# Semaphores of a finished stage: cleared between two barriers, or inside the next stage

## The chip, the cores and the metric

The kernel runs on one core of a Trainium2 chip. A core has five engines that run side by side, each with its own queue of instructions: TensorE (PE, with its weight loads as PEld), VectorE (DVE), ScalarE (ACT), GpSimd (POOL) and SyncE (SP), which here issues most of the transfers. They are kept in step by semaphores: an instruction adds to one when it is done, another waits until it has reached a count. The metric is the device time of one execution in microseconds (us), lower is better.

## The reference

Four layers of cross-attention and feed-forward work on `x` (4 x 256 x 256, fp32) and a context of 4 x 64 x 64. Each half layer normalises `x`, computes, and adds the result to `x`:

```python
x = x + L0_xattn(layernorm(x), ctx)   # plain attention, 16 heads, causal
x = x + L0_ffn(layernorm(x))          # 8 experts, the best one of them by softmax
x = x + L1_xattn(layernorm(x), ctx)   # latent attention with rope on queries and keys
x = x + L1_ffn(layernorm(x))          # ternary weights, silu(gate) * up, rms norm
x = x + L2_xattn(layernorm(x), ctx)   # latent attention, rope on the keys alone
x = x + L2_ffn(layernorm(x))          # shared expert + 1 of 8 routed experts
x = x + L3_xattn(layernorm(x), ctx)   # as L2
x = x + L3_ffn(layernorm(x))          # shared expert + 6 of 64 routed experts
```

## The kernel before

`program` strings seven blocks of work together: `layer0`; `roped_scores` and `attend_and_feed` for layer 1; then for each of layers 2 and 3 a `latent_layer` (attention) and a `routed_layer` (experts). Each is one `nc.Block()`: five instruction streams, one for each engine, written out by hand with waits. A block ends with a barrier: every engine drains, reports, and goes on only when all have reported. The profile gives that barrier the line of the block's first statement or of its `with`: L182 for `layer0`, L1449 for `roped_scores`, L1125 for `attend_and_feed`, L718 for `latent_layer`, L1795 for `routed_layer`.

Semaphores are taken by name through `Mem.sem`, which keeps a list of them in one `Semaphores` object. Layer 0 takes 62. Layer 1 takes 47 (23 in `roped_scores`, 24 in `attend_and_feed`). Layer 2 takes 79: 35 in `latent_layer`, 42 in `routed_layer`, `w_loaded` in `routed`, and `s_loaded` in `program`. Layer 3 takes its own in the same way. The numbers are used again, so a semaphore must be set to zero before another takes its place. That is what `recycle` does, three times: after `layer0`, ahead of layer 2, ahead of layer 3. It puts a barrier over all engines (L58), has SP clear each semaphore of the list one by one (L60), and puts a second barrier behind that (L61). It follows right on the barrier with which the block ended, and nothing else stands between them. Inside layer 1 and inside layers 2 and 3, between their two blocks, there is no `recycle`.

What opens the stage behind each `recycle`:

- `roped_scores`: SP issues four loads for group 1 (L1455, L1458, L1459, L1462) and then waits for pieces that PE makes before it issues those of group 2. ACT issues the feed-forward weights into `qw` (L1569 to L1572), and waits for the first of them. PE projects the first queries (L1497) from what layer 0 left.
- `latent_layer`: SP issues the loads of weight pairs 2 and 3 (`load_pair`, L709 and L710), and then waits for PE before it overwrites a pair that has been used. Pairs 0 and 1 were loaded a stage ahead (`load_pairs`), so PE starts on them at once (L765) and comes to pair 2 and 3 later.
- `routed_layer`: SP stores the normalised tokens (L1801). In layer 2 it then waits for the routing and for the shared expert (L1806, L1807) before it loads experts. In layer 3 it issues two loads of all experts (L1803, L1804) and then waits for the first tile of results, which it stores at L1831.

Of the kernel before, what the change touches and what calls it, by code (L numbers as in the profile page):

```python
# [35 lines left out]
class Chain:  # L36
# [3 lines left out]
    def __init__(self, eng):  # L40
        self.eng = eng
# [5 lines left out]
class Semaphores:  # L47


    def __init__(self, nc):  # L50
        self.nc, self.ctx, self.used = nc, ExitStack(), []

    def new(self, name):
        self.used.append(self.ctx.enter_context(self.nc.semaphore(name)))
        return self.used[-1]

    def recycle(self):
        self.nc.all_engine_barrier()  # L58
        for s in self.used:
            self.nc.sync.sem_clear(s)  # L60
        self.nc.all_engine_barrier()  # L61
        self.ctx.close()
        self.used = []


class Mem:


    sems = None
# [594 lines left out]
def latent_layer(nc, L, a, G, S, PV, xn, XT, val):  # L664
# [4 lines left out]
    with Mem(nc, f"lat{L}") as u:  # L669
# [29 lines left out]
        def slot(j):  # L699
            return G.pairs[:, j % 4, :] if j % 4 < 2 else more[:, j % 4 - 2, :]  # L700
# [7 lines left out]
        def load_pair(eng, j, sem):  # L708
            eng.dma_start(slot(j)[:, 0:C[5]], a[f"L{L}_wa"][j]).then_inc(sem, 16)  # L709
            eng.dma_start(slot(j)[DC * (j % 2):DC * (j % 2 + 1), C[5]:C[8]], a[f"L{L}_wb"][j]).then_inc(sem, 16)  # L710
# [7 lines left out]
        with nc.Block() as block:  # L718
            @block.sync
            def _(sp):  # L720
                load_pair(sp, 2, more_loaded[0])
                load_pair(sp, 3, more_loaded[1])
                for j in range(4, HP):
                    sp.wait_ge(m_made, (j - 4) // 2 + 1)
                    sp.wait_ge(kr_made, (j - 4) // 2 + 1)
                    sp.wait_ge(n_made, (j - 4) // 2 + 1)
                    load_pair(sp, j, G.pair_loaded[j % 4] if j % 4 < 2 else more_loaded[j % 4 - 2])
# [688 lines left out]
def roped_scores(nc, a, G, XT, SC, F, qw, begun):  # L1416
# [4 lines left out]
    with Mem(nc, "fold1") as u:  # L1421
# [27 lines left out]
        with nc.Block() as block:  # L1449
            @block.sync  # L1450
            def _(sp):
                for g in range(1, GROUPS):
                    if g > 1:
                        sp.wait_ge(piece_made, (g - 2) * PIECES + 4)
                    sp.dma_start(wa[:, CW[0]:CW[2]], a["L1_wa"][g, :, CW[0]:CW[2]]).then_inc(folds_loaded, 16)  # L1455
                    if g > 1:
                        sp.wait_ge(piece_made, (g - 2) * PIECES + 6)
                    sp.dma_start(wb[:], a["L1_wb"][g]).then_inc(kv_loaded, 16)  # L1458
                    sp.dma_start(wa[:, CW[2]:CW[4]], a["L1_wa"][g, :, CW[2]:CW[4]]).then_inc(kv_loaded, 16)  # L1459
                    if g > 1:  # L1460
                        sp.wait_ge(piece_made, (g - 2) * PIECES + 9)
                    sp.dma_start(wa[:, CW[4]:CW[5]], a["L1_wa"][g, :, CW[4]:CW[5]]).then_inc(qr_loaded, 16)  # L1462

            @block.tensor
            def _(pe):
# [200 lines left out]
def need(eng, sem, count):  # L1666

    if count > 0:
        eng.wait_ge(sem, count)


def routed_layer(nc, L, a, G, E, K, NTL, XT, xn, val, wa, wb, w_loaded, sw1, sw2, s_loaded, out=None):
# [19 lines left out]
    with Mem(nc, f"moe{L}") as u:  # L1692
# [94 lines left out]
        def load_experts(engine, half, n, into):  # L1787

            _, values = nc.values_load_multi_w_load_instructions(
                expert_row[0:1, half, n:n + 4], engines=[engine], min_val=0, max_val=E - 1,  # L1790
                skip_runtime_bounds_check_because="dispatch counts experts and keeps the smaller of that and E - 1")
            for i, v in enumerate(values):
                into[n + i] = v

        with nc.Block() as block:  # L1795
            @block.sync
            def _(sp):
                for t in range(NT):
                    if GLU:
                        sp.wait_ge(x_scaled, t + 1)  # L1800
                    sp.dma_start(xd[t * P:(t + 1) * P, :], xn[:, t, :]).then_inc(xd_stored, 16)  # L1801
                if not GLU:
                    sp.dma_start(wa[:].rearrange("p e c f -> p (e c f)"), a[f"L{L}_wa2"]).then_inc(w_loaded, 16)  # L1803
                    sp.dma_start(wb[:].rearrange("p e c o -> p (e c o)"), a[f"L{L}_wb2"]).then_inc(w_loaded, 16)  # L1804
                if GLU:
                    sp.wait_ge(rows_ready, 1)  # L1806
                    sp.wait_ge(s_made, SQ)  # L1807
                    seconds = {}

                def load_wa(n):  # L1810
                    if n % 4 == 0:
                        load_experts(mybir.EngineType.SP, 1, n, seconds)
                    need(sp, made, n - WR + 1)
                    sp.dma_start(wa_second[:, n % WR].rearrange("p c f -> p (c f)"),
                                 a[f"L{L}_wa2"].rearrange("p (e x) -> p e x", e=E)[:, bass.ds(seconds[n], 1), :].rearrange("p e x -> p (e x)")
                                 ).then_inc(wa_got[n % WR], 16)

                def load_wb(n):
                    need(sp, folded, n - WR + 1)
                    sp.dma_start(wb_second[:, n % WR].rearrange("p c o -> p (c o)"),  # L1820
                                 a[f"L{L}_wb2"].rearrange("p (e x) -> p e x", e=E)[:, bass.ds(seconds[n], 1), :].rearrange("p e x -> p (e x)")
                                 ).then_inc(wb_got[n % WR], 16)

                for i in range(-2, NTL):
                    if GLU and i + 2 < NTL:
                        load_wa(i + 2)
                    if GLU and 0 <= i + 1 < NTL:
                        load_wb(i + 1)
                    if i >= 0:
                        sp.wait_ge(y_kept, i + 1)  # L1830
                        sp.dma_start(ys[i * P:(i + 1) * P, :], y[:, i % YR, :]).then_inc(stored[i % YR], 16)  # L1831
                if out is not None:
                    for t in range(NT):
                        sp.wait_ge(added, (t + 1) * K)
                        sp.dma_start(out[t * P:(t + 1) * P, :], G.X[:, t, :]).then_inc(saved, 16)
                    sp.wait_ge(saved, 16 * NT)
# [453 lines left out]
def program(nc, a, out):  # L2290
    sems = Mem.sems = Semaphores(nc)
    G = Mem(nc, "g")
    with G:
# [15 lines left out]
        G.pairs = G.sb("pairs", [P, 2, 2048])  # L2309
        G.pair_loaded = [G.ctx.enter_context(nc.semaphore(f"pair_loaded{s}")) for s in range(2)]  # L2310
        G.pair_loads = 0

        def load_pairs(L):
            for p in range(2):
                nc.sync.dma_start(G.pairs[:, p, 0:1536], a[f"L{L}_wa"][p]).then_inc(G.pair_loaded[p], 16)
                nc.sync.dma_start(G.pairs[DC * p:DC * (p + 1), p, 1536:2048], a[f"L{L}_wb"][p]).then_inc(G.pair_loaded[p], 16)
# [13 lines left out]
        with Mem(nc, "L1q") as w:  # L2330
            XT = w.sb("XT", [P, KC, TOK])
            F = FirstFold(w, G)
            layer0(nc, a, G, XT, F)
            sems.recycle()
            qw = w.sb("qw", [P, 12, BANK])
            with Mem(nc, "L1a") as m:
                SC = m.sb("SC", [P, NT, NH, HL])
                roped_scores(nc, a, G, XT, SC, F, qw, 2)
                load_pairs(2)
                attend_and_feed(nc, G, SC, F.PV, XT, qw, 2)  # L2340
        for L, E in ((2, 8), (3, 64)):
            sems.recycle()
            with Mem(nc, f"L{L}w") as w:
                sw1 = w.sb("sw1", [P, 4, KC, 2, P] if L == 2 else [P, 4, KC, P])
                sw2 = w.sb("sw2", [P, 4, D])
                s_loaded = w.sem("s_loaded")
                XT = w.sb("XT", [P, KC, TOK])
                xn = w.sb("xn", [P, NT, D])
                val = w.sb("val", [P, NT, E])
                nc.scalar.dma_start(sw1[:], a[f"L{L}_sw1"]).then_inc(s_loaded, 16)  # L2350
                nc.scalar.dma_start(sw2[:], a[f"L{L}_sw2"]).then_inc(s_loaded, 16)
                with Mem(nc, f"L{L}a") as m:
                    S = m.sb("S", [P, KC, NB, NH, HL])
                    PV = m.sb("PV", [P, NB, HP, D])
                    latent_layer(nc, L, a, G, S, PV, xn, XT, val)
                if L == 2:
                    load_pairs(3)
                    routed(2, 8, 1, 12, XT, xn, val, [P, 8, KC, 1024], [P, 8, 4, D], sw1, sw2, s_loaded)
                else:
                    routed(3, 64, 6, 80, XT, xn, val, [P, 64, KC, P], [P, 64, 1, D], sw1, sw2, s_loaded, out)  # L2360
# [105 lines left out]
```

## Time and profile before

| what | value |
|---|---|
| time, median of 3 executions | 1147.66 us (1146.61 to 1147.79) |
| profiled execution, first to last instruction (span) | 1165.7 us |
| PE busy | 937.8 us, 80% |
| DVE busy | 597.4 us, 51% |
| ACT busy | 347.3 us, 30% |
| POOL busy | 338.1 us, 29% |
| data moved | 118.57 MB |

The three times are of executions without the profiler. The profile is of one more execution; its own time is known by its span alone. All positions below are microseconds from the start of that span. Semaphore, branch and transfer-issuing instructions do not count as busy, so SP has no busy time; its instructions are found by line or in the timeline of its queue (SPq).

### The profile page before, as it was taken

How to read it: one execution, taken by the hardware profiler on the slowest of the kernel's cores; microseconds unless marked ns; L12 is line 12 of the kernel's file. 1: busy time of each engine (PE TensorE's matmuls, PEld its weight loads, DVE VectorE, ACT ScalarE, POOL GpSimd, SP SyncE). 2: the span in 40 equal slices, each digit the busy share in tenths (PEclk: the TensorE clock that was granted, in tenths of full speed). 3: DMA queues.
4: the chain of work that ended last, by engine and by line, in shares of the span. 5: the costliest groups of instructions: out<-in, count | busy, mean ns of one | idle time of the engine just before them, and what ended most of it. 6: DMA issues, size and time to landing. Idle time of an engine off the chain costs nothing. (4 is left out here: it accounts for less than half of the span.)

```text
span 1165.7 us, 16034 instructions
## 1 busy us (share of the span) xinstructions
PE 937.8 (80%) x5306; PEld 590.0 (51%) x5306; DVE 597.4 (51%) x1292; ACT 347.3 (30%) x762; POOL 338.1 (29%) x410
## 2 busy tenths in 40 slices
PE   4799886999995889978998989956999857999600
PEld 2555433566553765655566544424567535666400
DVE  3877413667687712333774211122685663666633
ACT  2355451323422322212332312211333233444300
POOL 1145541212142410010142240021032115555276
PEclk9999997999997999987999989986999898999855
DMA  7000006110001000016000966835200683555343
GB/s 276 1 2 1 1 0 211 40 58 15 1 1 35 29 1 1 1 41 204 1 1 0 409 250 249 287 130 166 64 1 1 251 379 116 165 165 165 120 121 113
DMA packets 40496, 118.57 MB, mean 102 GB/s; under 512 B 7648, under 2 KB 25888, under 8 KB 37856
## 3 DMA queue, kind: packets, MB, share of 16 engines
q1 hardware_dynamic: 29024, 76.90, 18.6%
q0 software_dynamic: 7104, 19.41, 5.7%
q10 hardware_dynamic: 4288, 21.25, 4.6%
q8 instruction: 45, 0.74, 0.3%
q14 instruction: 35, 0.29, 0.1%
HBM read 102.32 MB, written 15.20 MB: 101 GB/s over the span
## 5 line engine op out<-in xcount | busy, mean ns | idle before, releaser
L1853 POOL DMA_INDIRECT g_pairs<-xd,moe_tok x80 | 76.4, 955 | 91.5 <-DVE moe_tok L2224 40.1
L1497 PE MATMUL fold_q_ps<-L1q_XT,L1q_M 128*128 128x512 f32 x192 | 94.1, 619 | 6.2 <-PEq L61 6.2
L1615 DVE TENSOR_TENSOR g_pairs<-fold_q_ps,L1q_tab 128x512 f32<-128x512 f32 x96 | 59.5, 683 | 31.1 <-PE fold_q_ps L1497 31.1
L1990 PE MATMUL moe_ps<-f_wb,moe_hT 128*64 x256 | 65.1, 384 | 6.8 <-ACT moe_hT L2103 5.2
L289 PE MATMUL L_u_ps<-L_wffn,L_fT 128*128 128x512 f32 x128 | 60.8, 610 | 0.0
L1157 PE MATMUL af_ps<-L1q_XT,L1q_qw 128*128 128x512 f32 x128 | 57.6, 593 | 0.0
L1497 PEld LDWEIGHTS fold_q_ps<-L1q_XT,L1q_M 128*128 128x128 f32 x192 | 35.4, 195 | 39.3 <-issue 38.9
L1859 POOL DMA_INDIRECT L3w_xn<-ys,moe_slot x48 | 45.5, 948 | 31.9 <-DMA ys<-g_pairs 17.5
L1261 DVE TENSOR_TENSOR af_hid<-af_sg,af_ps 128x512 f32<-128x512 f32 x16 | 11.0, 688 | 76.2 <-ACT af_sg L1205 76.2
L1656 POOL TENSOR_TENSOR fold_step<-fold_minus_q,fold_sc 128x512 bf16<-128x512 bf16 x12 | 13.9, 1155 | 121.7 <-DVE fold_minus_q L1637 121.7
L982 POOL TENSOR_TENSOR lat_E<-lat_E,lat_total 128x1024 f32<-128x1024 f32 x14 | 26.7, 1909 | 73.4 <-DVE lat_total L1022 73.4
L1990 PEld LDWEIGHTS moe_ps<-f_wb,moe_hT 128*64 128x64 f32 x256 | 32.4, 138 | 29.6 <-issue 20.3
L2233 DVE COPY g_pairs<-moe_ps 128x256 f32<-128x256 f32 x80 | 31.8, 421 | 28.2 <-PE moe_ps L1992 17.3
L1975 PE MATMUL moe_ps<-moe_wa_second,moe_xT 128*64 128x512 f32 x96 | 46.0, 624 | 0.0
L1972 PE MATMUL moe_ps<-f_wa,moe_xT 128*64 x96 | 46.0, 624 | 0.0
L1972 PE MATMUL moe_ps<-f_wa,g_pairs 128*64 x320 | 45.3, 286 | 0.1
L1975 PE MATMUL moe_ps<-L3w_XT,g_pairs 128*64 128x128 f32 x320 | 45.3, 286 | 0.0
L2285 DVE SCALAR_TENSOR_TENSOR g_X<-L3w_xn,moe_weight,g_X 128x256 f32<-128x256 f32 x48 | 23.2, 484 | 40.9 <-DMA L3w_xn<-ys,moe_slot 38.3
L1992 PE MATMUL moe_ps<-L3w_XT,moe_hT 128*64 128x256 f32 x160 | 43.3, 393 | 0.0
L109 POOL TENSOR_TENSOR lat_sm<-lat_sm,g_power 128x1 f32<-128x1 f32 x32 | 6.5, 203 | 119.5 <-DVE lat_sm L104 119.5
L1140 PE MATMUL af_ps<-L1q_PV,af_pT 128*128 128x256 f32 x128 | 34.1, 426 | 8.0 <-ACT af_pT L1217 6.6
L2252 DVE TENSOR_TENSOR moe_r<-moe_sg,moe_ps 128x512 f32<-128x512 f32 x12 | 8.3, 688 | 62.4 <-ACT moe_sg L2124 62.4
(384 smaller groups left out, 2266.9 us busy)
## 6 DMA issues: line engine op xcount, KB each, us to landing
moe_wa_second<-in_L_wa SPq DMA_DIRECT2D x12, 1024.0 KB, 4.9
ys<-g_pairs SPq DMA_DIRECT2D x80, 128.0 KB
g_pairs<-in_L_wa SPq DMA_DIRECT2D x8, 768.0 KB, 6.9
lat_more<-in_L_wa SPq DMA_DIRECT2D x8, 768.0 KB, 6.6
L2w_XT<-in_L_wb SPq DMA_DIRECT2D x12, 512.0 KB, 5.5
f_wb<-in_L_wb ACTq DMA_DIRECT2D x1, 4096.0 KB, 37.6
fold_wa<-in_L_wa SPq DMA_DIRECT2D x3, 896.0 KB, 4.7
L_wffn<-in_L_w ACTq DMA_DIRECT2D x1, 2048.0 KB, 11.0
```

The lines of the kernel that those rows point to most:

```text
L289: mm = nc.tensor.matmul(u_ps[:, n % 2].rearrange("p e o -> p (e o)"), fT[:, t % 2, c, :], wffn[:, c, 2 * i:2 * i + 2, :].rearrange("p e o ...
L1140: mm = nc.tensor.matmul(a_ps[:, 0:D], pT[:, t % 2, j, :], PV[:, t // 2, j, :], start=j == 0, stop=j == HP - 1)
L1157: mm = nc.tensor.matmul(g_ps[:, g, :], wg[:, c, k, g, :], XT[:, k, h * BANK:(h + 1) * BANK], start=k == 0, stop=k == KC - 1)
L1497: mm = nc.tensor.matmul(q_ps[:, n % 2, x, :], F.M[:, g % 2, ic, x, c * P:(c + 1) * P], XT[:, ic, half * BANK:(half + 1) * BANK], start=ic ...
L1615: return nc.vector.tensor_tensor(dst.rearrange("p (b t) -> p b t", b=2), q_ps[:, p, x, :].rearrange("p (b t) -> p b t", b=2), F.tab[:, c, ...
L1853: nc.gpsimd.indirect_dma_start(out=x[:, n % R, :], out_offset=None, in_=xd, in_offset=bass.IndirectOffsetOnAxis(ap=tok[:, n:n + 1], axis=0 ...
L1859: nc.gpsimd.indirect_dma_start(out=rows[:, c % RR, :], out_offset=None, in_=ys, in_offset=bass.IndirectOffsetOnAxis(ap=slot[:, c:c + 1], a ...
L1972: nc.tensor.matmul(h_ps[0:SUB, (n % 2) * HB + b, 0:F], xT[:, n % XR, c, 0:SUB], wa[:, bass.ds(experts[n], 1), c, b * F:(b + 1) * F].rearra ...
L1975: mm = nc.tensor.matmul(h_ps[SUB:P, (n % 2) * HB + b, 0:F], xT[:, n % XR, c, SUB:P], wa_second[:, n % WR, c, b * F:(b + 1) * F], start=c = ...
L1990: nc.tensor.matmul(y_ps[0:SUB, n % 2, 0:D], hT[:, n % 2, c, 0:SUB], wb[:, bass.ds(experts[n], 1), c, :].rearrange("p e o -> p (e o)"), sta ...
L1992: mm = nc.tensor.matmul(y_ps[SUB:P, n % 2, 0:D], hT[:, n % 2, c, SUB:P], wb_second[:, n % WR, c, :], start=c == 0, stop=c == FC - 1)
L2233: nc.vector.tensor_copy(y[:, n % YR, :], y_ps[:, n % 2, 0:D]).then_inc(y_kept, 1)
```

## The change

`recycle` goes. `turn` takes its place and issues no instruction: it sets the list of the finished stage aside as dead and starts a new one, and gives back the numbers of the list that was dead before. `clear_dead` has SP clear the dead list, with no barrier, at a place inside the next stage: in `latent_layer` behind the loads of pairs 2 and 3, in `roped_scores` behind the loads of group 1, in `routed_layer` behind the token stores and the loads that follow them. There is a new `turn` between `latent_layer` and `routed_layer`, so that each block of layers 2 and 3 has a list of its own. `s_loaded`, which is used across that point, becomes two semaphores that live as long as the program.

```diff
-    def recycle(self):
-        self.nc.all_engine_barrier()
-        for s in self.used:
-            self.nc.sync.sem_clear(s)
-        self.nc.all_engine_barrier()
-        self.ctx.close()
-        self.used = []
+    def turn(self):
+        if self.dead:
+            self.dead[0].close()
+        self.dead = (self.ctx, self.used)
+        self.ctx, self.used = ExitStack(), []
+
+    def clear_dead(self):
+        if self.dead:
+            for s in self.dead[1]:
+                self.nc.sync.sem_clear(s)
+            self.dead = (self.dead[0], [])
...
                 load_pair(sp, 2, more_loaded[0])
                 load_pair(sp, 3, more_loaded[1])
+                Mem.sems.clear_dead()
                 for j in range(4, HP):
...
                     sp.dma_start(wa[:, CW[4]:CW[5]], a["L1_wa"][g, :, CW[4]:CW[5]]).then_inc(qr_loaded, 16)
+                    if g == 1:
+                        Mem.sems.clear_dead()
...
                     sp.dma_start(wb[:].rearrange("p e c o -> p (e c o)"), a[f"L{L}_wb2"]).then_inc(w_loaded, 16)
+                Mem.sems.clear_dead()
                 if GLU:
                     sp.wait_ge(rows_ready, 1)
...
+        G.s_loaded = {L: G.ctx.enter_context(nc.semaphore(f"s_loaded{L}")) for L in (2, 3)}
...
             layer0(nc, a, G, XT, F)
-            sems.recycle()
+            sems.turn()
...
         for L, E in ((2, 8), (3, 64)):
-            sems.recycle()
+            sems.turn()
...
-                s_loaded = w.sem("s_loaded")
+                s_loaded = G.s_loaded[L]
...
                     latent_layer(nc, L, a, G, S, PV, xn, XT, val)
+                sems.turn()
```

## Rows read from the trace of the kernel before

**Rows 1.** Head of the page.
```profile
span 1165.7 us, 16034 instructions
```

**Rows 2.** Busy time by stretch: length, engines with instructions, PE clock, DMA share, GB/s.
```profile
174.40:179.60 5.20, 0.00 (x0) 0.00 (x0) 0.00 (x0) 0.00 (x0) 0.00 (x0) 0.50 0.02 6
516.50:519.80 3.30, 0.00 (x0) 0.00 (x0) 0.00 (x0) 0.00 (x0) 0.00 (x0) 0.50 0.00 0
788.70:794.20 5.50, 0.00 (x0) 0.00 (x0) 0.00 (x0) 0.00 (x0) 0.00 (x0) 0.50 0.00 1
sum 14.00, PE 0.00 PEld 0.00 DVE 0.00 ACT 0.00 POOL 0.00; mean PE 0.00 PEld 0.00 DVE 0.00 ACT 0.00 POOL 0.00
```

**Rows 3.** Line 60 in each stretch: ns min/median/max, first and last start.
```profile
L60 SPq EVENT_SEMAPHORE_RANGE_CLEAR  x62: 25/30/44, 175.3 to 179.3; - x62
...
L60 SPq EVENT_SEMAPHORE_RANGE_CLEAR  x47: 25/25/30, 516.9 to 519.6; - x47
...
L60 SPq EVENT_SEMAPHORE_RANGE_CLEAR  x79: 25/30/34, 789.1 to 794.0; - x79
```

**Rows 4.** Barriers by line, SP's last event in each, same columns.
```profile
L182 SPq EVENT_SEMAPHORE  x1: 17/17/17, 174.4 to 174.4; - x1
...
L61 SPq EVENT_SEMAPHORE  x3: 17/17/17, 179.6 to 794.2; - x3
...
L1449 SPq EVENT_SEMAPHORE  x1: 17/17/17, 374.1 to 374.1; - x1
```

**Rows 5.** Timeline of SP's queue: start, length, line, transfer.
```profile
374.16 0.33 SPq L2315 DMA_DIRECT2D g_pairs<-in_L_wa  x1
...
181.16 0.94 SPq L1462 DMA_DIRECT2D fold_wa<-in_L_wa  x1
198.21 0.33 SPq L1455 DMA_DIRECT2D fold_wa<-in_L_wa  x1
...
521.37 0.47 SPq L710 DMA_DIRECT2D lat_more<-in_L_wb  x1
528.16 0.33 SPq L709 DMA_DIRECT2D g_pairs<-in_L_wa  x1
```

**Rows 6.** SP's waits: us in total, times, longest.
```profile
SPq L1807 <- PE moe_ps L1873: 9.5, 1, 9.5
SPq L1831 <- DVE g_pairs L2233: 67.5, 4, 58.6
```

**Rows 7.** Timeline at the stage starts; in brackets idle before, and releaser.
```profile
179.68 3.75 PE L1497 MATMUL fold_q_ps<-L1q_XT,L1q_M 128*128 128x512 f32 x4 [6.15 <-PEq L61]
185.46 0.62 ACT L1544 CAST fold_wbf<-L1q_qw 128x512 bf16<-128x512 f32 x1 [11.21 <-DMA L1q_qw<-in_L_gu]
186.92 0.59 PE L1474 MATMUL fold_aux<-fold_ab,fold_ones 128*128 128x512 bf16 x1 [3.49 <-ACT fold_ab L1547]
...
532.48 1.12 PE L765 MATMUL lat_ps<-lat_more 128*64 128x256 f32 x4 [2.64 <-DMA lat_more<-in_L_wb]
...
805.91 1.12 PE L765 MATMUL lat_ps<-lat_more 128*64 128x256 f32 x4 [2.50 <-DMA lat_more<-in_L_wb]
```

**Rows 8.** Busy time by stretch, columns as in group 2, around the clock's changes.
```profile
170.00:173.00 3.00, 2.02 (x17) 0.95 (x18) 0.35 (x1) 0.97 (x2) 0.00 (x0) 0.68 0.00 0
...
190.00:192.00 2.00, 1.96 (x6) 1.15 (x4) 1.04 (x2) 0.01 (x1) 0.00 (x0) 0.60 1.04 387
...
536.00:538.00 2.00, 2.00 (x25) 1.42 (x24) 0.81 (x1) 0.00 (x0) 0.00 (x0) 0.92 0.31 103
...
808.00:810.00 2.00, 2.00 (x20) 1.24 (x12) 0.99 (x1) 0.00 (x0) 0.00 (x0) 0.65 0.96 346
```

**Rows 9.** DMA queues in 174.4 to 179.6, then 788.7 to 794.2: packets, MB, share.
```profile
q8 instruction: 1, 0.02, 1.4%
q14 instruction: 2, 0.02, 1.0%
...
q14 instruction: 1, 0.01, 0.5%
```

More of the change, by code:

```diff
@@ L50, in __init__ @@
     def __init__(self, nc):
-        self.nc, self.ctx, self.used = nc, ExitStack(), []
+        self.nc, self.ctx, self.used, self.dead = nc, ExitStack(), [], None
     def new(self, name):
```

## The prediction

> **What bounds the kernel now.** I began with the head of the page: the span is 1165.7 us [rows 1], and with the busiest engine at 80% (table above) the kernel is a row of dependent stages, not one full engine. So the share of any engine decides nothing here; what counts is what happens at the seams that the change touches. I therefore looked up the lines of the two barriers and of the clears in `recycle` (58, 60, 61), and from their positions got three stretches: from the end of the block's own barrier to the end of the second barrier of `recycle`. Busy time by stretch [rows 2] is the view that carries the whole prediction: in all three, PE, PEld, DVE, ACT and POOL have not one instruction between them, and the DMA engines stand at a share of 0.02 at most. They sum to 14.00 us. The reader should see that these are holes across all engines at once, with no transfer of data in flight that could go on landing behind them.
>
> **What is removed.** Each hole is two parts. SP clears 62, 47 and 79 semaphores [rows 3]; first to last start is 4.0, 2.7 and 4.9 us, in sum 11.6 us, that is 11.6 / 188 = 62 ns each. The rest, 14.0 - 11.6 = 2.4 us, is three times two barriers with their drains, 0.8 us a time. The holes are bounded by events of SP in the barriers: 174.4 (end of the barrier of line 182) to 179.6 (line 61) for the first [rows 4]. What follows the hole begins at once: PE at 179.68, 0.1 us behind the event [rows 4, 7]. The question is whether work would start as promptly behind the block's own barrier. It does where no `recycle` stands: the barrier of line 1449 ends at 374.1, and SP's next load is at 374.16 [rows 4, 5]. So what the change takes out is the whole of each hole: 5.2 + 3.3 + 5.5 = 14.0 us.
>
> **Does the next stage move up by as much?** Only if what opens it is issued at its start. In the first, ACT waits until 185.46 for the load of `qw`, and PE waits for ACT until 186.92 [rows 7]; by the code ACT issues that load at the start of the stage, so it comes earlier by the same 5.2 us. In layers 2 and 3 the first wait for a transfer is that of PE at 532.48 and 805.91, for a second pair that SP issues as the stage's first act [rows 7]. Nothing in these openings hangs on a transfer from an earlier stage that is still on its way, as the DMA share in the holes shows [rows 2]. So the stages shift as a whole, and I count the 14.0 us in full.
>
> **What is added: the clears on SP inside the stages.** They are now five lists: 62 in `roped_scores`, 47 in `latent_layer` of layer 2, 35 in `routed_layer` of layer 2, 43 in `latent_layer` of layer 3 (42 and `w_loaded`; `s_loaded` is out), and 35 more in `routed_layer` of layer 3, whose like was not cleared before. That is 222 at 62 ns: 3.8, 2.9, 2.2, 2.7 and 2.2 us. Queued behind them on SP are the next transfers, so each has to fit into the time in which SP would wait anyway:
>
> - `roped_scores`: the last load of group 1 leaves SP at 181.16 + 0.94 = 182.10, the next is at 198.21 [rows 5]. Cover 16.1 us against 3.8.
> - `latent_layer`, layer 2: 521.37 + 0.47 = 521.84 to 528.16 [rows 5]. Cover 6.3 us against 2.9. Layer 3 repeats the pattern with 2.7 us to hide.
> - `routed_layer`, layer 2: SP waits 9.5 us at line 1807 for the shared expert [rows 6], against 2.2.
> - `routed_layer`, layer 3: SP waits 58.6 us for the first tile of results [rows 6], against 2.2.
>
> All five are hidden, the narrowest by 3.4 us, so they cost nothing; the covers run from the stage's start and move with it. If the narrowest cover were gone, 2.9 us would be late at the load of pair 4. No transfer changes its place on ACT's or POOL's queue, and `turn` and the renamed `s_loaded` issue nothing.
>
> **Two things that the holes may have been hiding.** First, code. While the engines stood in the first hole, three packets of instructions were fetched: one on q8 with 1.4% of 16 engines over 5.2 us, 0.014 x 16 x 5.2 = 1.2 us, and two on q14 with 0.8 us together; in the third hole one, 0.005 x 16 x 5.5 = 0.4 us [rows 9]. If each stalled the engine that needs it, 2.4 us would come back. But SP ran through its clears in that time and may be the engine that fetched, and at line 1449, without a hole, nothing was late. I take 0 of the 0 to 2.4 us. The Trainium skill, "Runtime: NRT & Kernel Launch", section "Instruction fetch mechanics", speaks against the change here: the next block of code is fetched ahead in sequence, and a taken branch to a place outside what is held makes the engine wait for a transfer. By that rule the sum would be 14.0 - 2.4 = 11.6 us, by the row at line 1449 it is 14.0.
>
> Second, TensorE's clock. It fell to its lower level of 1.2 GHz (0.50) ahead of or in each hole and was back at 2.4 GHz only well into the next stage [rows 2, 8]. In the first it was granted in full from 191.6 (0.60 in a slice of 2 us from 190 leaves 0.4 us of it), so from 186.92, where PE resumes, 4.7 us passed at the lower level; in layer 2 from 532.48 to 536.3, 3.8 us; in layer 3 from 805.91 to 809.4, 3.5 us [rows 7, 8]. At full clock these 12.0 us would be half as long: at most 6.0 us more to gain. The same stretch once more at the lower level, after each opening, would lose 6.0 us. PE idles before the first opening for 6.15 us now [rows 7] and for about 1 us after the change, but the clock had fallen at about 171, ahead of the hole, while PE still worked in pieces (0.68 in 170 to 173) [rows 8]. So shorter idle doesn't plainly keep the clock up, and I take 0 between -6.0 and +6.0, and 2 us either way for the likely case. The Trainium skill, "TensorE: Matmul & The Clock Gate", section "Part 1: The HAM clock gate", has the clock fall after idling and return after sustained work; by that rule shorter holes can only help, and the sum would be up to 14.0 + 6.0 = 20.0 us.
>
> **The sum against the time.** The profiled execution has a span of 1165.7 us [rows 1], 18.0 us above the median of 1147.66 without the profiler. In its own time the change makes 1165.7 - 14.0 = 1151.7. For the median I scale the 14.0 by 1147.66 / 1165.7 = 0.985: 13.8 us, so 1147.66 - 13.8 = **1133.9 us**. What the profiler adds to a clear isn't shown. From below: if a clear costs only its own duration of 30 ns and the gaps between two are the profiler's, the holes are 188 x 0.030 + 2.4 = 8.0 us, and the time is 1139.7. From above: the full 14.0 us, 1133.7. I stay near the upper end, because in general the kernel loses only 1.5% of its time without the profiler.
>
> **The rivals.**
>
> A. The clears are much cheaper without the profiler, and the gain is between 8 and 11 us: 1136.7 to 1139.7. For it: the idle between two clears is half of their pitch, and the profile can't say whose it is. Against it: the whole execution is inflated by 1.5% only. Chance 0.14.
>
> B. The clock gives on top: shorter holes bring the higher level earlier, and 2 to 6 us are added: 1127.9 to 1131.9. Against it: the fall at 171 ahead of a hole. Chance 0.12.
>
> C. Code comes late at the stage starts, 2.4 us back: 1133.9 + 2.4 = 1136.3. Against it: line 1449. Chance 0.08.
>
> D. The change doesn't do what it says: the stages open at the same time as before, since something that was under way in the holes sets their start. Then 1147.7. Against it: no data in flight in the holes. Chance 0.03.
>
> E. Slower: a clear costs more beside engines that post to semaphores all the time, and holds back SP's loads in the stages, in `latent_layer` first. With c for one, the loads come late by 47c - 6.3 in layer 2, 43c - 6.3 in layer 3 and 62c - 16.1 in layer 1, in sum 152c - 28.7 where all three exceed their cover. It eats the 13.8 us at c = 0.28 and is slower by 0.2% from c = 0.30 us, five times the 62 ns of now; at 0.35 us it gives 1147.7 - 13.8 + 24.5 = 1158.4. For it: the clears of now ran while nothing else did. Against it: the factor of five. Chance 0.03.
>
> **How the numbers follow.** The forecast, 1133.9, gets 0.60; its own range is 2 us either way for the clock, 1131.9 to 1135.9. To 0.60 come C, nearly all of A and the near half of B, so the range is **1130.5 to 1139.0**: it leaves out the ends of A and B, D and E, some 0.15. What a measurement of this kernel can tell from no change is about 0.2%, 2.3 us. A, B, C and the forecast are faster by more: 0.94. D is the same: 0.03. E is slower: 0.03.
>
> **What would show it.** In the profile after, lines 58 to 61 are gone; SP's loads stand within 0.1 us of the event that ends the barriers of lines 182, 1125 and 1795 as numbered now; the stages between the seams are as long as before to within 2 us each. The clears show on SP inside five stretches of waiting, and the waits behind them (the next loads of SP, lines 1807 and 1831) are shorter by 2 to 4 us, with the loads no later against their stage. Wrong it would be if PE, DVE or ACT opened a stage with a new idle time of over 1 us, if the load of pair 4 came more than 6.3 us behind that of pair 3, or if the low clock reached further into a stage than 12 us. If lines and stretches come out as said and the median falls by only 8 to 11 us, A is right.

## The result, and the profile after

The changed kernel takes 1134.29 us (median of 4 executions, 1132.51 to 1136.51), the kernel before in the same measurement 1147.13 us. The ratio is 0.9903, with a 95% interval of 0.9882 to 0.9925. Two further measurements on the same footing, told below, gave 0.9911 (0.9878 to 0.9944) and 0.9920 (0.9891 to 0.9949). So the change is worth 9 to 13 us. One execution, of the kernel with six clears each, ran slow (1172.9 us at a granted clock of 0.875) and stands in no time given below. The forecast of 1133.9 us was hit; the gain behind it had been put at 13.8 us.

Where the holes stood in [rows 2 and 4], the barriers of the blocks are now all there is. Here are SP's events in two of them, and the clears in three of the five stages that now have some, by line in the profile after (columns as in [rows 3]):

```profile
L187 SPq EVENT_SEMAPHORE  x1: 17/17/17, 177.1 to 177.1; - x1
...
L1131 SPq EVENT_SEMAPHORE  x1: 17/17/17, 513.6 to 513.6; - x1
...
L67 SPq EVENT_SEMAPHORE_RANGE_CLEAR  x62: 25/30/44, 179.5 to 183.6; - x62
L67 SPq EVENT_SEMAPHORE_RANGE_CLEAR  x47: 25/30/30, 515.8 to 518.4; - x47
...
L67 SPq EVENT_SEMAPHORE_RANGE_CLEAR  x35: 25/30/31, 669.1 to 671.5; - x35
```

And the openings of the first stage, of layer 2's attention and, in the last two lines, of layer 3's attention in the timeline, with SP's queue, which answer to [rows 5 and 7]:

```profile
177.15 0.34 SPq L1461 DMA_DIRECT2D fold_wa<-in_L_wa  x1
177.18 3.68 PE L1505 MATMUL fold_q_ps<-L1q_XT,L1q_M 128*128 128x512 f32 x4 [1.04 <-PEq L187]
...
178.68 0.80 SPq L1468 DMA_DIRECT2D fold_wa<-in_L_wa  x1
183.63 0.62 ACT L1552 CAST fold_wbf<-L1q_qw 128x512 bf16<-128x512 f32 x1 [6.76 <-DMA L1q_qw<-in_L_gu]
185.10 0.58 PE L1482 MATMUL fold_aux<-fold_ab,fold_ones 128*128 128x512 bf16 x1 [4.23 <-ACT fold_ab L1555]
...
196.62 0.33 SPq L1461 DMA_DIRECT2D fold_wa<-in_L_wa  x1
...
513.71 0.34 SPq L714 DMA_DIRECT2D lat_more<-in_L_wa  x1
513.76 1.98 PE L771 MATMUL lat_ps<-g_pairs 128*64 128x256 f32 x8 [3.53 <-PEq L1131]
515.24 0.47 SPq L715 DMA_DIRECT2D lat_more<-in_L_wb  x1
522.02 0.34 SPq L714 DMA_DIRECT2D g_pairs<-in_L_wa  x1
525.86 1.12 PE L771 MATMUL lat_ps<-lat_more 128*64 128x256 f32 x4 [2.60 <-DMA lat_more<-in_L_wb]
...
782.13 0.34 SPq L714 DMA_DIRECT2D lat_more<-in_L_wa  x1
782.17 1.98 PE L771 MATMUL lat_ps<-g_pairs 128*64 128x256 f32 x8 [15.62 <-PEq L1803]
```

SP's first load follows the barrier by 0.05 and 0.11 us, where 5.2 and 3.3 us lay; behind the third barrier, at 782.1, SP and PE start within 0.1 us. The 62 clears run from 179.5 to 183.6, and SP's next load leaves at 196.62, when PE has made the pieces it waits for, 19.5 us after the stage's first load (18.6 before: 179.64 to 198.21); the 47 run from 515.8 to 518.4, and the load of pair 4 leaves at 522.02, which is 8.3 us after the stage's first load, as before (519.85 in the timeline of before to 528.16 [rows 5]). In layer 2's experts SP's wait for the shared expert, which was 9.5 us [rows 6], is shorter by the clears:

```profile
SPq L1840 <- DVE g_pairs L2242: 132.5, 40, 50.6
...
SPq L1816 <- PE moe_ps L1882: 6.6, 1, 6.6
```

The first line, the wait at 1831 as numbered before, seems 8 us shorter than the 58.6 of [rows 6]. But in a second profile of the kernel before its longest is 51.1 us, so it is shorter by 0.5 us here, and by 1.3 and 2.2 us in the two later profiles of the changed kernel, where 2 to 4 us were foreseen.

So each step at the seams is in the trace. What is not explained by them is in the stages themselves. The view is busy time by stretch (length, engines, PE clock, DMA share, GB/s), for the three stages behind the seams, each from the end of its hole. First the kernel before, in the profile of which the prediction was made:

```profile
179.60:374.10 194.50, 171.54 (x846) 104.34 (x846) 131.11 (x191) 55.93 (x91) 47.02 (x38) 0.94 0.15 49
519.80:640.80 121.00, 109.67 (x656) 74.64 (x656) 69.76 (x109) 34.82 (x61) 25.09 (x39) 0.92 0.18 59
794.20:913.10 118.90, 109.09 (x656) 74.48 (x656) 69.76 (x109) 35.19 (x61) 25.09 (x39) 0.93 0.18 56
sum 434.40, PE 390.30 PEld 253.46 DVE 270.63 ACT 125.94 POOL 97.20; mean PE 130.10 PEld 84.49 DVE 90.21 ACT 41.98 POOL 32.40
```

Then the changed kernel:

```profile
177.10:372.50 195.40, 171.69 (x846) 104.34 (x846) 131.17 (x191) 55.92 (x91) 47.02 (x38) 0.94 0.15 49
513.60:634.90 121.30, 110.46 (x656) 74.44 (x656) 69.72 (x109) 34.81 (x61) 25.09 (x39) 0.92 0.18 59
782.10:904.50 122.40, 112.20 (x656) 76.19 (x656) 69.74 (x109) 35.19 (x61) 25.09 (x39) 0.92 0.17 54
sum 439.10, PE 394.35 PEld 254.97 DVE 270.63 ACT 125.92 POOL 97.20; mean PE 131.45 PEld 84.99 DVE 90.21 ACT 41.97 POOL 32.40
```

The same instructions in the same stages take 4.7 us more: DVE, ACT and POOL are busy as long as before to 0.1 us, PE by 4.05 us longer. One profile of each is not enough for that, though: in a second one of the kernel before, below, PE is busy 394.27 us, as long as here.

### The profile page after: what moved, and what is told of

It reads as the page before. It is cut to its first block and busy times, and to the rows that moved or that the text cites. A ratio compares the mean times of both kernels' runs of the same rounds, so it can differ in the third digit from the quotient of the medians.

```text
span 1132.7 us, 16002 instructions
## 1 busy us (share of the span) xinstructions
PE 929.1 (82%) x5306; PEld 586.7 (52%) x5306; DVE 594.2 (52%) x1292; ACT 348.8 (31%) x762; POOL 340.2 (30%) x410
## 5 line engine op out<-in xcount | busy, mean ns | idle before, releaser
L1999 PEld LDWEIGHTS moe_ps<-f_wb,moe_hT 128*64 128x64 f32 x256 | 33.8, 137 | 18.6 <-issue 7.8
L1981 PEld LDWEIGHTS moe_ps<-f_wa,g_pairs 128*64 128x64 f32 x320 | 34.6, 139 | 6.8 <-issue 6.8
```

The costliest lines, as they stand in the source:

```text
L1981: nc.tensor.matmul(h_ps[0:SUB, (n % 2) * HB + b, 0:F], xT[:, n % XR, c, 0:SUB], wa[:, bass.ds(experts[n], 1), c, b * F:(b + 1) * F].rearra ...
L1999: nc.tensor.matmul(y_ps[0:SUB, n % 2, 0:D], hT[:, n % 2, c, 0:SUB], wb[:, bass.ds(experts[n], 1), c, :].rearrange("p e o -> p (e o)"), sta ...
```

## The experiments

All times are medians, ratios are to the kernel before measured on the same chip in the same hour.

**The kernel before, profiled again** (no edit).

> The kernel before, unchanged, profiled once more. The first profile of it has a span 18 us above the median of the times, the profile of the changed kernel one 2 us below. If the 18 us belong to that one execution, this span comes out near 1145 us, and the stages that no seam touches are as long as in the changed kernel; the three holes are 14.0 us again. If they belong to the kernel before, its last stage is again some 24 us longer than that of the changed kernel (252.5 against 228.2 us).

The span is 1144.4 us at a time of 1146.19 us. The experts of layer 3 take 227.0 us, as in the changed kernel (228.2), and the holes are 5.2, 3.3 and 5.6 us. So the 18 us between the first profile and the median were not the profiler's: that one execution spent 252.5 us in its last stage. Its three stages behind the seams sum to 437.0 us, 2.6 us more than in the first profile:

```profile
180.20:374.60 194.40, 171.38 (x846) 104.17 (x846) 131.26 (x191) 55.93 (x91) 46.99 (x38) 0.95 0.15 49
520.30:641.80 121.50, 110.65 (x656) 75.36 (x656) 69.74 (x109) 34.81 (x61) 25.07 (x39) 0.93 0.17 59
796.20:917.30 121.10, 112.24 (x656) 76.55 (x656) 69.73 (x109) 35.20 (x61) 25.07 (x39) 0.91 0.16 55
sum 437.00, PE 394.27 PEld 256.08 DVE 270.73 ACT 125.94 POOL 97.12; mean PE 131.43 PEld 85.36 DVE 90.24 ACT 41.98 POOL 32.37
```

**Three clears each, in the holes of the kernel before.**

```diff
         for s in self.used:
-            self.nc.sync.sem_clear(s)
+            for _ in range(3):
+                self.nc.sync.sem_clear(s)
```

> The kernel before, each clear in the holes issued three times, so 376 clears more. If a clear costs 62 ns also without the profiler, the time rises by 23 us, from 1147 to 1170. If half of the pitch is the profiler's (rival A, 30 ns a clear), it rises by 11 us, to 1158. If the holes don't set when the stages open (rival D), it stays at 1147.

1168.45 us against 1146.23, ratio 1.0181 (1.0150 to 1.0212). 22.2 us for 376 clears are 59 ns each, without the profiler; the interval leaves 46 to 65 ns. The holes in its trace:

```profile
176.80:189.50 12.70, 0.00 (x0) 0.00 (x0) 0.00 (x0) 0.00 (x0) 0.00 (x0) 0.50 0.00 1
526.00:535.10 9.10, 0.00 (x0) 0.00 (x0) 0.00 (x0) 0.00 (x0) 0.00 (x0) 0.50 0.00 1
807.60:822.60 15.00, 0.00 (x0) 0.00 (x0) 0.00 (x0) 0.00 (x0) 0.00 (x0) 0.50 0.00 1
sum 36.80, PE 0.00 PEld 0.00 DVE 0.00 ACT 0.00 POOL 0.00; mean PE 0.00 PEld 0.00 DVE 0.00 ACT 0.00 POOL 0.00
```

They grew by 36.8 - 14.0 = 22.8 us, and the time by 22.2. So the price of a clear in the profile is its price without the profiler, and a hole counts in full when it grows. Rivals A and D fall, although two of the measurements below give a gain in the range of A.

**One clear for a run of numbers, in the holes of the kernel before.**

```diff
-        for s in self.used:
-            self.nc.sync.sem_clear(s)
+        nums = sorted(s.num for s in self.used)
+        lo = nums[0]
+        for n, m in zip(nums, nums[1:] + [None]):
+            if m != n + 1:
+                self.nc.sync.sem_clear(range(lo, n + 1))
+                lo = m
```

> The kernel before, with its two barriers in each hole, but the list is cleared by one instruction for each run of neighbouring numbers in place of one for each semaphore. At 62 ns a clear nearly the 11.6 us of clears go and some 2.4 us of barriers stay: 1136. At 30 ns a clear 5.6 us go: 1141. With rival D nothing: 1147.

1133.68 us, ratio 0.9886 (0.9856 to 0.9916). Four clears do the work of 188, of 82 to 134 ns each:

```profile
L63 SPq EVENT_SEMAPHORE_RANGE_CLEAR  x4: 82/109/134, 177.3 to 786.2; - x4
```

The holes are 1.2, 0.8 and 0.8 us in its trace. So the gain of the change can be had where the clears stood, with both barriers in place.

**Two barriers back, and sixteen, in the changed kernel.**

```diff
             layer0(nc, a, G, XT, F)
+            nc.all_engine_barrier()
+            nc.all_engine_barrier()
             sems.turn()
...
         for L, E in ((2, 8), (3, 64)):
+            nc.all_engine_barrier()
+            nc.all_engine_barrier()
             sems.turn()
```

> The changed kernel with two barriers put back at each of the three old places, no clear between them. They should cost the 2.4 us that the holes had beside the clears: 1134.3 + 2.4 = 1136.7, which is the time of the run with clears by range. If clears inside the stages cost something by themselves (rival E), this one is slower than that one by as much; if shorter idle of TensorE between stages is what gains (rival B), the 0.8 us that come back cost less or more than 2.4 us by the phase of the clock.

1132.03 us, ratio 0.9886 (0.9857 to 0.9915): the 2.7 us of holes that are in its trace don't show in the time, which is no higher than that of the changed kernel. Sixteen in a row at each place price the barrier better:

> The changed kernel with sixteen barriers in a row at each of the three old places, no clear between them: the price of a barrier, measured by itself. If two of them are worth the 0.8 us that the holes had beside the clears, this is 8 x 2.4 = 19 us above the changed kernel. If the run with two back was right that they cost nothing, it is equal to it.

1152.36 us, 17.1 us above the changed kernel on the same chip; 48 barriers, 0.36 us each. Its holes:

```profile
174.60:181.00 6.40, 0.00 (x0) 0.00 (x0) 0.00 (x0) 0.00 (x0) 0.00 (x0) 0.50 0.02 5
517.20:522.60 5.40, 0.00 (x0) 0.00 (x0) 0.00 (x0) 0.00 (x0) 0.00 (x0) 0.50 0.01 2
792.90:798.60 5.70, 0.00 (x0) 0.00 (x0) 0.00 (x0) 0.00 (x0) 0.00 (x0) 0.50 0.00 1
sum 17.50, PE 0.00 PEld 0.00 DVE 0.00 ACT 0.00 POOL 0.00; mean PE 0.00 PEld 0.00 DVE 0.00 ACT 0.00 POOL 0.00
```

So two barriers are worth 0.7 us a place and 2.1 us in all, a little under the 2.4 of the prediction. The run with two shows nothing of it; with an interval of 3 us to either side that may be chance, or something of 2 us went the other way.

**The changed kernel, measured twice more.**

> The changed kernel once more, beside the three kernels below on one chip. By the prediction 13.8 us under the kernel before. The run with three clears each in the holes gave 22.2 us for 376 more clears, 59 ns each without the profiler, so 188 of them are 11.1 us; if the barriers are worth their 2.4 us as well, the gain is 13.5 us; if putting two barriers back costs nothing, as the run with them back suggests, it is 11.1 us.

> The changed kernel a third time, beside the three kernels below: 0.989 to 0.991 of the kernel before, as in its first two measurements. If the 8 us by which the run with three clears each was faster are chance, this one and the repeat of that one come out within 3 us of each other.

1135.31 against 1144.08 us (0.9911), and 1135.31 against 1144.36 (0.9920). The price list from the two runs above says 11.1 us for 188 clears and 2.1 for the barriers, 13.2 in all; these two measurements give 8.8 and 9.1. Their stages behind the seams, first the second profile, then the third:

```profile
175.30:371.00 195.70, 171.67 (x846) 104.37 (x846) 131.20 (x191) 55.93 (x91) 46.96 (x38) 0.94 0.15 49
512.00:636.70 124.70, 113.43 (x656) 76.59 (x656) 69.74 (x109) 34.82 (x61) 25.05 (x39) 0.90 0.17 58
784.40:906.20 121.80, 112.44 (x656) 76.01 (x656) 69.74 (x109) 35.19 (x61) 25.06 (x39) 0.91 0.16 55
sum 442.20, PE 397.55 PEld 256.98 DVE 270.69 ACT 125.94 POOL 97.07; mean PE 132.52 PEld 85.66 DVE 90.23 ACT 41.98 POOL 32.36
```

```profile
176.40:372.10 195.70, 171.59 (x846) 104.34 (x846) 131.13 (x191) 55.90 (x91) 46.95 (x38) 0.94 0.15 49
513.10:636.40 123.30, 111.44 (x656) 75.64 (x656) 69.70 (x109) 34.80 (x61) 25.04 (x39) 0.91 0.18 58
783.70:905.70 122.00, 112.02 (x656) 76.34 (x656) 69.72 (x109) 35.18 (x61) 25.01 (x39) 0.91 0.17 55
sum 441.00, PE 395.05 PEld 256.32 DVE 270.55 ACT 125.89 POOL 97.00; mean PE 131.68 PEld 85.44 DVE 90.18 ACT 41.96 POOL 32.33
```

**Three clears each inside the stages of the changed kernel, and again; three each outside attention alone.**

```diff
             for s in self.dead[1]:
-                self.nc.sync.sem_clear(s)
+                for _ in range(3):
+                    self.nc.sync.sem_clear(s)
```

> The changed kernel with each clear inside the stages issued three times: 186, 141, 105, 129 and 105 clears, at 59 to 62 ns some 11.3, 8.5, 6.3, 7.8 and 6.3 us. The waits of SP that cover them are about 17, 6.3, 9, 6.2 and 50 us, so the loads of pair 4 come 2.2 and 1.6 us later, and PE reads pair 4 only about 5 us after it has landed. So by the prediction the time is that of the changed kernel within 1 us. If a clear beside working engines costs much more than in a hole (rival E), or delays other engines' semaphores, 444 more clears show it.

1127.32 us, ratio 0.9856 (0.9827 to 0.9885). Not the same as the changed kernel but 8.0 us under it, with 444 clears more: rival E falls at this price, and something unforeseen came in.

> The run with three clears each inside the stages, repeated. If its 0.9856 against 0.9911 was real, it is again 5 to 8 us under the changed kernel; if chance, equal to it within 3 us.

1130.34 us, 0.9873 (0.9847 to 0.9899), 5.0 us under the changed kernel on its chip. In the third kernel `clear_dead` in `latent_layer` keeps one clear each.

> Three clears each in the first stage and in the two expert stages, one each in the two attention stages, where SP's load of pair 4 then leaves at 8.3 us of the stage again and not at 10.6 and 10.0. If the gain of the run with three clears everywhere comes from that postponed load, this one is equal to the changed kernel; if it comes from the other three places or from chance, it is 5 to 8 us under it or anywhere between.

1132.58 us, 0.9902 (0.9873 to 0.9931), between the two and apart from neither.

**The load of pair 4 held until pair 3 has landed,** in the changed kernel. SP gets one wait more, ahead of the loads of pairs 4 and 5; the loads of the later pairs are queued behind it, and PE's use of them behind those.

```diff
                 Mem.sems.clear_dead()
+                sp.wait_ge(more_loaded[1], 32)
                 for j in range(4, HP):
```

> The changed kernel with one wait more: in the attention of layers 2 and 3, SP holds the loads of pairs 4 and 5 until pair 3 has landed. Pair 3 then shares the DMA engines with less, and PE, which waits for it until 12.2 us of the stage, should go on up to 1 us earlier; pair 4 is issued at some 12 in place of 8.3 us and lands some 7 us later, at 19, ahead of its reader at 21. If the postponed load is what made the run with three clears each faster, this is 5 to 8 us under the changed kernel. If not, it is equal to it, or slower where pair 4 comes too late.

1131.91 us, 0.9884 (0.9859 to 0.9910), 3.4 us under the changed kernel, with intervals that overlap. In its trace, layer 2's attention:

```profile
513.34 0.34 SPq L714 DMA_DIRECT2D lat_more<-in_L_wa  x1
...
525.43 0.34 SPq L714 DMA_DIRECT2D g_pairs<-in_L_wa  x1
525.46 1.12 PE L772 MATMUL lat_ps<-lat_more 128*64 128x256 f32 x4 [2.35 <-DMA lat_more<-in_L_wb]
```

Pair 4 leaves at 12.1 us of the stage in place of 8.3, and PE has pair 3 at 12.1 in place of 12.2 to 12.3. The foreseen 1 us of earlier landing is not there, so this is not shown to be the cause of the gain of three clears. The fastest version on record is that with three clears each. What goes with its gain is told under the clock below; what causes it is open.

**Six clears each inside the stages.** The edit is as above with 6.

> The changed kernel with each clear inside the stages issued six times: some 22.5, 17, 12.7, 15.5 and 12.7 us. This is past all covers but the last: SP's next loads are late by about 5 us in the first stage, 10.7 in layer 2's attention, 4 in its experts, 9.3 in layer 3's attention. With some 5 us of slack behind the loads of the two attention stages, these lose about 5.5 and 4 us, the experts of layer 2 about 4, the first stage 0 to 5: 13 to 19 us above the changed kernel in all. If the time stays the same, the clears were never near their cover; if it rises by 40 us and more, they cost more beside working engines.

1144.30 us, 9.0 us above the changed kernel, where 13 to 19 were expected. In layer 2's attention pair 4 leaves 19.0 us into the stage, 10.7 late as worked out, and PE waits for it:

```profile
510.81 0.34 SPq L715 DMA_DIRECT2D lat_more<-in_L_wa  x1
...
529.85 0.34 SPq L715 DMA_DIRECT2D g_pairs<-in_L_wa  x1
...
535.01 0.65 PE L772 MATMUL lat_ps<-g_pairs 128*64 128x256 f32 x4 [2.89 <-DMA g_pairs<-in_L_wb]
```

The two attention stages are 130.1 and 126.3 us long, some 7 and 4 over those of the changed kernel, near the 5.5 and 4 expected. The expectation missed in the other two places: the first stage, 193.8 us, lost nothing, and the experts of layer 2 took 148.5 us against 147.2 to 147.7, some 1 us in place of 4. The 282 clears in layer 2's attention start from 512.9 to 529.7 us, 60 ns each. So the cover of the load of pair 4 was real and of the size that was read from before, and a clear beside working engines costs what it costs in a hole.

## Why the prediction was right, and where it was not

- **The holes**: right. They are gone in whole, the next work follows the block's barrier within 0.2 us, and the price of 62 ns a clear is 59 ns without the profiler. Rival A, that the profiler had made the clears dear, is refuted by the run with three in a hole.
- **The clears on SP**: right. All five lists lie in waits of SP, and it took six clears each to make the loads late enough to cost. In the expert stage of layer 2 the wait at line 1807 went from 9.5 to 6.6 us. The wait at line 1831 became shorter by 0.5 to 2.2 us, less than foreseen.
- **Code**: right for what the traces show. No engine opens a stage with a stall of its own; PE starts 0.1 to 0.2 us behind the barrier at all three seams. So what is missing from the gain is not rival C, though its 2.4 us would be near the amount. The fetch rule of the Trainium skill ("Runtime: NRT & Kernel Launch", "Instruction fetch mechanics") didn't bite at these seams.
- **The stages shift as a whole**: nearly. ACT has the first part of `qw` 6.5 us after it is asked for (177.15 to 183.63), where it was 5.8 us, and SP's loads of group 2 leave 0.9 us later against their stage; SP's loads and PE's waits in attention stand against theirs as before. The stages were to be as long as before to within 2 us; that of layer 3's attention is 3.5 us longer than in the first profile and 2 us longer when the profiles of each kernel are averaged.
- **The clock, taken at 0**: this is the step that failed in size. It cost some 2 to 4 us, at the edge of the 2 us either way of the likely case or past it, and rival B, the only one on the clock, had expected a gain from it. With only two levels, the time at 1.2 GHz in a stretch is twice (1 - clock) of its length. In the three stages behind their holes, the profiles of the kernel before have 23.3 + 19.4 + 16.6 = 59 and 19.4 + 17.0 + 21.8 = 58 us of it; those of the changed kernel 62, 70 and 68 us. The mean is 8.0 us more; if all of it fell on matmuls, which take twice as long there, it would cost 4.0 us (an estimate). The stages themselves grew from 435.7 (mean of 434.4 and 437.0) to 440.5 us (mean of 439.1, 442.2 and 441.0, less 0.3 us of openings): 4.8 us. Not all of that was lost: the second block of layer 1, between the first and the second seam, took 142.4 us in both profiles before and 141.0 to 141.1 us in all three after, which makes up for the 1.1 us by which the first stage grew. And layer 0, which the change doesn't touch, took 174.4 and 175.1 us before and 175.3 to 177.1 us after, so single profiles move by nearly as much as what is looked for.

  The timed executions show it more surely, as the span and granted clock of nearly each are on record. Over 39 of the kernel before the means are 1143.6 us and 0.9129, over 16 of the changed kernel 1132.8 us and 0.9152: 199 and 192 us at the low level. Outside the 14 us of holes that is 185 against 192, 7 us more (95% interval 2.7 to 11.5), which is 3.5 us if all of it fell on matmuls, and 2.0 us at the 0.29 us of time for each us at the low level that the 39 executions show among themselves (both estimates). The mean times, 1145.4 and 1134.9 us, differ by 10.5 us, 3.5 us less than the holes. So the clock goes with more than half of what is missing, perhaps with all of it.

  The sign that was named for this, the low clock reaching more than 12 us into a stage, was set wrongly: by the prediction's own reading it reached 16.5 and 15.2 us behind the second and third hole before the change (519.8 to 536.3, 794.2 to 809.4).

  The Trainium skill ("TensorE: Matmul & The Clock Gate", "Part 1: The HAM clock gate") has the clock fall after idling and return after sustained work. The trace agrees where the clock came back in the first stage, with PE busy 1.96 of 2.00 us [rows 8]. That shorter idle can only help was my conclusion, not the page's sentence.
- **The profiler's 18 us**: wrong. They belonged to one execution, in the last stage, which no hole opens. The factor of 0.985 made from them moved the sum by 0.2 us only.

That the forecast time was met is in part luck. The kernel before in that measurement was at the upper end of what it shows (1147.1 us, and 1144.1 to 1146.2 us in the later ones), so that a gain of 12.8 us was read there, and the 1147.66 us from which the forecast starts lie 2.3 us above the mean of the 39 later executions. Against all three measurements 13.8 us was some 1 to 5 us too much, against the means 3.3 us. Two of the three gains, 8.8 and 9.1 us, fall where rival A put them, for another reason than A's.

What stays open is why the changed kernel has more time at the low clock. The missing hole by itself is not shown to be the cause. If it only moved the low time from the hole to the matmuls behind it, the increase would lie where the stages open. In the first 25 us of the three stages the low level took 44 and 48 us before and 42, 51 and 53 us after, some 3 of the 8 us; in the first stage it took less than before (a clock of 0.79 in all three profiles, 0.76 and 0.77 before). And other kernels without long holes don't show the increase. Those with holes of 0.7 to 1.2 us have 53 and 57 us at the low level in the three stages, which take 433.8 and 437.0 us; those with three clears each inside 55 and 56 us, at 434.3 and 437.2; those with three clears outside attention and with pair 4 held 60 and 63 us, at 437.5 and 439.2. That the clock goes with the length is plain: over 13 profiles of the kernels above (all but that with six clears each) an attention stage is longer by 0.42 us (layer 2) and 0.47 us (layer 3) for each us at the low level, with correlations of 0.91 and 0.90. It also goes with the gain of three clears: over 12 timed executions that kernel has 184 us at the low level, 8 less than the changed kernel, which by the same two estimates is 2.3 to 4 of the 5.7 us by which its mean time, 1129.2 us, is lower.

## What to carry to other kernels

A stretch in which every engine and the DMA are empty has the profile's duration as its price: here 22.8 us more of it in the trace were 22.2 us more of time. Multiply the suspected instruction to check that before arguing about the profiler. But what follows the stretch is a different execution once it is cut out: here 3.5 of the 14 us were missing from the mean gain, and at least 2 of them went with more time at the low clock, for a reason that is open, so compare the stages and the granted clock too, over more than one execution of each kernel, before a gain of 1% is put down to the cut alone. If semaphores must be cleared, clear a run of numbers by one instruction: here it gave the same gain, and no question arises of what is still in use.

## What the runs showed of the hardware that was not expected

- A clear by range took 82 to 134 ns, where one of a single semaphore took 25 to 44 ns, and 59 to 62 ns with the gap to the next: four cleared what took 188.
- A barrier over all five engines, with nothing under way, took 0.36 us (17.1 us for 48).
- 444 more clears on SP beside working engines cost nothing that shows: two measurements of that kernel were 8 and 5 us under the same kernel without them.
- The time at the low clock differs from one execution of a kernel to the next: layer 0 of the changed kernel took 177.1 us at a granted clock of 0.95 and 175.3 us at 0.97.
